# Linear attention on eight cores: Wq's scale taken before z of tile 8, the gated output bias added before q, its two rows loaded before emb_W

## The chip, the cores and the metric

The kernel runs on 8 cores of one Trainium2 chip (cores 0 to 3 are one die, 4 to 7 the other). All run the same program, on their own data. The metric is the device time of the slowest core, in microseconds (us), from one launch. Engines are named as in the profile: PE is TensorE, DVE VectorE, ACT ScalarE, POOL GpSimd, SP the engine that issues most DMAs.

## The reference

```python
def _L0_cond_ref(x, emb, gate_msa, norm_g, norm_b, Wq, bq, Wk, bk, Wv, bv, emb_W, emb_b, sn_g, sn_b, out_W, out_b):
    H = 16
    ...
    B, T, D = x.shape            # 2, 2048, 512
    dh = D // H
    xn = layer_norm(x, norm_g, norm_b)
    q = (xn @ Wq + bq).reshape(B, T, H, dh)
    k = (xn @ Wk + bk).reshape(B, T, H, dh)
    v = (xn @ Wv + bv).reshape(B, T, H, dh)
    q = jax.nn.softmax(q, axis=-1)
    k = jax.nn.softmax(k, axis=1)
    ctx = jnp.einsum('bnhd,bnhl->bhdl', k, v)
    y = jnp.einsum('bnhd,bhdl->bnhl', q, ctx).reshape(B, T, D)
    emb_out = jax.nn.silu(emb) @ emb_W + emb_b
    scale, shift = jnp.split(emb_out, 2, axis=-1)
    h = layer_norm(y, sn_g, sn_b) * (1.0 + scale) + shift
    h = jax.nn.silu(h) @ out_W + out_b
    return x + gate_msa * h
```

## The kernel before

Four cores share one batch entry. Each core computes k for all 2048 tokens of its batch (16 token tiles of 128), but q, y and the output only for its own 512 tokens (the first four tiles, kept in `x_own`). No core talks to another.

The large products are made of pairs of fp16 numbers. A matrix is scaled by a power of two so that it fits fp16, its rounded value is the high part, and what is left is the low part; a product is high x high + high x low + low x high. The scale of a weight comes from its largest magnitude: `size_part` (DVE reduces each row), `size_weight` and DVE's `spread_size` (a diagonal matrix), PE's `spread_size(n)` (a product with ones that spreads the numbers over partitions), `power_of_size` and `scale_weight` (DVE). With the scale there, ACT writes the high part of Wq (`high_weight_q`) and DVE the low one (`low_weight(wq, ...)`).

The stages on PE are:

1. `bias_k(i)`, the product of norm_b with Wk, `turn_z` (transposes of z's first tiles), `warming_products` (128x128 products of the identity whose result isn't used), and `first_group_k`, k of the first four tiles.
2. `product_k(h, j)` for groups h = 1 to 3 of four tiles and column blocks j = 0 to 3, 12 matmuls of 512 columns each. After (3, 1) stands `spread_bias(0)`, which spreads the bias row of q; it waits for `t_bias_ready`, the sum that DVE makes in `sum_bias(0, raw_b)` from Wq's rows and norm_b.
3. `product_q(t)` for the four own tiles, 12 matmuls each, into PSUM banks 0 and 1 in turn; DVE's `keep_q(t)` takes q out.
4. `product_g`, z transposed times exp(k), 192 matmuls of 512 columns; between them `turn_q(0)`, `turn_q(1)`, the product with emb_W's sum (`t_emb`), `spread_bias(1)` and `spread_size(2)`.
5. `product_ctx`, `turn_q(2)`, `product_y`, the normalisation of y and its transposes (`turn_step`), and the output product (`out_high`, `out_low`).

Beside that, z is made per tile by ACT (`make_z`, the exact value), DVE (`high_z`, the fp16 part) and POOL (`low_z`, the rest); POOL also makes the inverse standard deviations (`root_x`, for y `root_y`). ACT evaluates exp(k) (`exp_k`), DVE takes its column maxima first (`column_max(h, j)`, at h = 3 also `finish_max`) and its low part after (`low_e`). exp(k) is transposed by DMA, which SP issues as the parts come ready.

Nothing schedules this: each engine's order is the order in which its block is written, and engines meet at semaphores. DVE's block in the k stage is a loop over (h, j) with extra work hung on certain (h, j); ACT's is a written list. POOL does `low_z` of tile 15, then waits for q; after `normalise_q` it runs `gate_residual`, which multiplies out_b's row by the gate's row (`gob_row`, `gate_row`) and adds it to `x_own`, and then `scale_value_weight`. emb_W comes in two halves (`emb_parts`): the front one into `raw_c`, whose place exp(k)'s halves take later, the back one into `raw_a`, where Wk was.

## Time and profile before

| | us |
|---|---|
| median of 3 runs (lowest, highest) | 154.57 (154.39, 171.57) |
| profiled execution, its device time | 154.08 |
| its span, slowest core (core 4) | 152.3 |
| spans of the eight cores | 148.3 to 152.3 |
| PE busy on core 4 | 137.4 (90%) |
| DVE busy | 116.2 (76%) |
| ACT busy | 71.2 (47%) |
| POOL busy | 66.8 (44%) |

The span runs from a core's first instruction to its last; the device time of the same execution is 1.8 us longer. PE is busy for 90% of the span, but a busy PE may run at the lower of two clocks, so its busy time is not all work. The profile's times are from the start of the span of the core that is named.

### The profile page before, as it was taken

The numbers are of one execution on the slowest core, as the hardware profiler recorded it, in microseconds if no ns is written. First come the engines' busy times: TensorE is split into PE (matmuls) and PEld (weight loads), VectorE is DVE, ScalarE is ACT, GpSimd is POOL, SyncE is SP. The second block draws the span as 40 slices with busy tenths as digits, with TensorE's granted clock in tenths as the row PEclk, the third lists the DMA queues.
The fourth block names the chain that finished last, engine by engine and source line by source line (L and its number), as shares of the span: only waits on it lengthen the run. The fifth ranks groups of instructions, "written<-read, shape, count | busy, mean of one in ns | idle before, by whom it ended". The sixth has DMA issues, their size and how long they took to land.

```text
span 152.3 us, 2186 instructions; the slowest of 8 cores (148.3 to 152.3 us)
## 1 busy us (share of the span) xinstructions
PE 137.4 (90%) x761; PEld 79.5 (52%) x761; DVE 116.2 (76%) x233; ACT 71.2 (47%) x123; POOL 66.8 (44%) x87
## 2 busy tenths in 40 slices
PE   0399999899999993899999999999999999978992
PEld 0388889754444441334344444456444567864541
DVE  0589999179899289957798999999994381687692
ACT  3046319794491641049958890109205411158600
POOL 4264795998690000000066993995891000072000
PEclk9999999999999999569999999999999999999999
DMA  3999930956999997432746709640382000000026
GB/s 114 205 330 302 291 145 15 258 149 132 160 278 223 228 327 168 170 127 52 138 78 129 138 0 66 122 92 0 71 167 40 4 0 0 0 0 0 4 79 197
DMA packets 32526, 19.03 MB, mean 125 GB/s; under 512 B 27875, under 2 KB 28163, under 8 KB 32516
## 3 DMA queue, kind: packets, MB, share of 16 engines
q1 hardware_dynamic: 32464, 18.88, 52.5%
q8 instruction: 6, 0.10, 0.3%
q14 instruction: 4, 0.03, 0.1%
q10 hardware_dynamic: 52, 0.02, 0.1%
HBM read 11.03 MB, written 1.05 MB: 79 GB/s over the span
## 4 chain that ended last, share of the span: by engine, by line
PE 56%; DVE 18%; POOL 9%; issue 6%; DMA 5%; ACT 3%; SPq 2%; DVEq 0%; POOLq 0%
PE ps L1065 27%; PE ps L986 7%; DMA x_own<-in_x 5%; PE ps L1014 5%; DVE k_max L642 4%; PE ps L1203 4%; POOL z L330 3%; DVE z L628 3%; PE ps L1188 3%; POOL root L385 3%; DVE bn L619 2%; PE ps L1165 2%; PE ps L1096 2%; DVE wq L759 2%; PE ps L1251 2%
## 5 line engine op out<-in xcount | busy, mean ns | idle before, releaser
L1065 PE MATMUL ps<-zT,z 128*128 128x512 f16 x192 | 42.4, 379 | 0.0
L1014 PE MATMUL ps<-zT,wk 128*128 128x512 f16 (+1 forms) x208 | 41.1, 358 | 0.0
L1014 PEld LDWEIGHTS ps<-zT,wk 128*128 128x128 f16 x208 | 20.8, 101 | 20.0 <-issue 4.0
L1065 PEld LDWEIGHTS ps<-zT,z 128*128 128x128 f16 x192 | 18.7, 98 | 21.5
L330 POOL TENSOR_TENSOR z<-z_sb,z 128x512 f16<-128x512 f32 x16 | 19.0, 1214 | 4.4 <-ACT z_sb L446 4.4
L342 POOL TENSOR_TENSOR x_ring<-x_ring,q_max 128x512 f32<-128x512 f32 x4 | 5.3, 1330 | 33.0 <-DVE q_max L708 33.0
L661 DVE TENSOR_TENSOR raw_c<-z_sb,raw_c 128x512 f16<-128x512 f32 x16 | 15.6, 997 | 1.5 <-ACT raw_c L495 1.3
L473 ACT ACTIVATE kT<-ps,inv_k 128x512 f32<-128x512 f32 x16 | 10.7, 680 | 8.0 <-PE ps L1014 8.0
L642 DVE TENSOR_REDUCE k_max<-kT 128x1 f32<-128x512 f32 x16 | 10.5, 676 | 5.2 <-ACT kT L473 5.1
L490 ACT ACTIVATE z_sb<-kT,m_neg 128x512 f32<-128x512 f32 x16 | 11.4, 710 | 5.9 <-DVE m_neg L655 5.9
L495 ACT ACTIVATE raw_c<-z_sb 128x512 f16<-128x512 f32 x16 | 10.1, 630 | 6.5 <-DMA zT<-raw_c 6.0
L628 DVE TENSOR_SCALAR z<-x_ring,mv,root 128x512 f16<-128x512 f32 x12 | 8.2, 728 | 4.8 <-POOL root L385 4.8
L446 ACT ACTIVATE z_sb<-x_ring,nmr,root 128x512 f32<-128x512 f32 x12 | 9.0, 808 | 4.4 <-POOL nmr L389 4.4
L986 PE MATMUL ps<-wq,zT 128*128 128x512 f16 x48 | 10.7, 379 | 0.0
L468 ACT ACTIVATE zT<-ps 128x1024 f16<-128x1024 f16 x6 | 6.0, 1021 | 8.7 <-PE ps L998 8.7
L425 POOL TENSOR_SCALAR y_half_v<-y_mv 128x1 f32<-128x1 f32 (+1 forms) x3 | 0.7, 235 | 19.2 <-DVE y_mv L925 19.2
L373 POOL TENSOR_SCALAR wv<-wv,cols 128x512 f32<-128x512 f32 x4 | 7.7, 1946 | 2.2 <-DVE t_bias L674 2.2
L1007 PE MATMUL ps<-cols,raw_a 128*128 128x1 f32 x32 | 6.8, 322 | 1.5 <-DVE cols L768 1.5
L986 PEld LDWEIGHTS ps<-wq,zT 128*128 128x128 f16 x48 | 4.6, 98 | 6.0 <-DVE x_ring L703 0.5
L619 DVE BATCH_NORM_STATS2 bn<-x_ring 128x6 f32<-128x512 f32 x12 | 7.6, 678 | 0.0
L1007 PEld LDWEIGHTS ps<-cols,raw_a 128*128 128x128 f32 x32 | 6.7, 296 | 1.7 <-DVE cols L768 1.6
L503 ACT ACTIVATE x_ring<-ps 128x512 f32<-128x512 f32 x4 | 2.3, 596 | 11.1 <-PE ps L1075 11.1
(128 smaller groups left out, 218.2 us busy)
## 6 DMA issues: line engine op xcount, KB each, us to landing
x_ring<-in_x SPq DMA_DIRECT2D x6, 512.0 KB, 10.3
raw_a<-in_Wk SPq DMA_DIRECT2D x4, 256.0 KB, 6.4
raw_b<-in_Wq SPq DMA_DIRECT2D x1, 1024.0 KB, 14.8
raw_c<-in_emb_W SPq DMA_DIRECT2D x1, 1024.0 KB, 6.9
wv<-in_Wv SPq DMA_DIRECT2D x1, 1024.0 KB, 6.6
raw_a<-in_emb_W SPq DMA_DIRECT2D x1, 1024.0 KB, 8.8
raw_b<-in_out_W SPq DMA_DIRECT2D x1, 1024.0 KB, 6.5
out_own<-z_sb SPq DMA_DIRECT2D x3, 256.0 KB, 3.0
```

Of the source, the lines that this page charges most:

```text
L330: pool.tensor_tensor(zl[:, t, :], z_sb[:, t // 2 % 2, t % 2, :], zh[:, t, :], ALU.subtract).then_inc(S["zl_ready"], 1)
L473: act.activation(kT[:, j, h * W:(h + 1) * W], ps[:, K_BANK + j, :], ACT.Identity, scale=inv_k[:, 0:1]).then_inc(S["k_ready"], 1)
L490: act.activation(ek[:, n % ES, :], kT[:, j, h * W:(h + 1) * W], ACT.Exp, bias=m_neg[:, j:j + 1], accum_out=s_part[:, j, h:h + 1]).then_inc ...
L495: act.activation(eT[:, n % ES, 0, :], ek[:, n % ES, :], ACT.Copy).then_inc(S["eh_ready"], 1)
L619: dve.bn_stats(bn6[:, t % TG, :], x_of(g)[:, u, :]).then_inc(S["x_stats"], 1)
L628: dve.tensor_scalar(zh[:, t, :], x_of(g)[:, t % 2, :], mv[:, t, 0:1], root[:, t:t + 1], ALU.subtract, ALU.mult).then_inc(S["zh_ready"], 1)
L642: dve.tensor_reduce(k_max[:, j, h:h + 1], kT[:, j, h * W:(h + 1) * W], AX.X, ALU.max).then_inc(S["kmax_done"], 1)
L661: dve.tensor_tensor(eT[:, n % ES, 1, :], ek[:, n % ES, :], eT[:, n % ES, 0, :], ALU.subtract).then_inc(S["el_ready"], 1)
L986: last = pe.matmul(ps[:, bank, :], part(j), w[:, s, j, :], start=(n == 0), stop=(n == 3 * C - 1))
L1007: last = pe.matmul(ps[:, BIAS_BANK, j:j + 1], raw_a[:, i, j * P:(j + 1) * P], cols[:, NB + i:NB + i + 1], start=(i == 0 and j == 0), stop= ...
L1014: last = pe.matmul(ps[:, K_BANK + j, first:end], wk[:, s, i, j * P:(j + 1) * P], zT[:, zT_slot(h), sz, i, first:end], start=(begins and i ...
L1065: last = pe.matmul(ps[:, G_BANK + c, :], z[:, t, c * P:(c + 1) * P], e[:, s, t % TG, :], start=(t == 0 and n == 0), stop=(t == 2 * NP - 1 ...
```

## The change

Seven edits of order, and no change in what is computed:

- DVE takes Wq's magnitude (`size_part(raw_b, 0, C)`, `size_weight(1, True)`) directly ahead of `high_z(4)` (z of tile 8) and its scale behind it; they stood at (1, 0), (1, 1) and (2, 1) of the loop. PE's `spread_size(1)` moves from behind product (2, 1) into `first_group_k`. ACT writes Wq's high part behind `keep_k(1, 0)`, not behind `keep_k(2, 1)`. DVE's `low_weight(wq, ...)` moves from (2, 2) to (1, 1), and `sum_bias(0, raw_b)` from (2, 3) to (2, 0).
- emb_W goes through `raw_a` in both halves. `sum_emb_front` moves on DVE from (2, 3) to behind `low_e(3)`; SP issues the front half behind z's transposes and the back half behind the fourth transpose of exp(k), where it waits for `emb_front_summed`. ACT's first `exp_k` no longer waits for it.
- POOL runs `gate_residual` ahead of `sub_q_max`; the gate's and the bias's row are issued ahead of emb_W and Wv, not behind them.
- `product_q(2)` writes to the bias bank and waits for `bias_ready`, not for `keep_q(0)`; `product_q(3)` waits for `keep_q(0)`, not for `keep_q(1)`.
- In PE's first stage `turn_z(1)` stands ahead of `spread_size(0)`, the warming products are 12 in a row (before: four ahead of each of the four parts of `bias_k(2)`), and `bias_k(2)` and `bias_k(3)` move behind `turn_z(3)` and behind the first group's block 1. `pair_stats(3)` moves behind Wk's low part on DVE.
- At the end `turn_q(3)` stands ahead of `product_y(0)`.
- y's first tile is normalised by DVE (`normalise_first`, subtract the mean, then multiply by the root, without POOL's two steps for the product of mean and root), directly behind its statistics; its second by ACT behind the second `silu`. Before, ACT had the first and DVE the second, behind all four statistics.

```diff
@@ SP @@
-                elif t == 3 * TG - 1:
-                    sp.dma_start(emb_parts[0], chunked(emb_W)[:, 0:C // 2, :]).then_inc(S["emb_front_in"], 16)
-
-            sp.dma_start(wv[:, :, :], chunked(Wv)).then_inc(S["wv_in"], 16)
-
+            sp.dma_start(gate_row[:, :], as_row(cond).broadcast_to([P, D])).then_inc(S["gate_in"], 16)
+            sp.dma_start(gob_row[:, :], as_row(out_b).broadcast_to([P, D])).then_inc(S["outb_in"], 16)
             sp.wait_ge(S["wk_lo"], C)
             sp.wait_ge(S["kb_done"], 1)
-            sp.dma_start(emb_parts[1], chunked(emb_W)[:, C // 2:C, :]).then_inc(S["emb_back_in"], 16)
-            sp.dma_start(gate_row[:, :], as_row(cond).broadcast_to([P, D])).then_inc(S["gate_in"], 16)
-            sp.dma_start(gob_row[:, :], as_row(out_b).broadcast_to([P, D])).then_inc(S["outb_in"], 16)
+            sp.dma_start(emb_part, chunked(emb_W)[:, 0:C // 2, :]).then_inc(S["emb_front_in"], 16)
+            sp.dma_start(wv[:, :, :], chunked(Wv)).then_inc(S["wv_in"], 16)
...
+                if n == C - 1:
+                    sp.wait_ge(S["emb_front_summed"], 1)
+                    sp.dma_start(emb_part, chunked(emb_W)[:, C // 2:C, :]).then_inc(S["emb_back_in"], 16)
@@ POOL @@
+            pool.wait_ge(S["gate_in"], 16)
+            gate_residual()
             sub_q_max(0)
...
-            pool.wait_ge(S["z_ready"], 2 * NO)
-            gate_residual()
             scale_value_weight()
@@ ACT @@
-            for j in range(C):
-                keep_k(1, j)
-                if j in (0, 1):
-                    make_z(12 + 2 * j)
-                    make_z(13 + 2 * j)
-            keep_k(2, 0)
-            keep_k(2, 1)
+            keep_k(1, 0)
             act.wait_ge(S["scale_ready"], 2)
             for i in range(C):
                 high_weight_q(i)
-            keep_k(2, 2)
-            keep_k(2, 3)
+            keep_k(1, 1)
+            make_z(12)
+            make_z(13)
...
-            normalise_y(0)
-            for j in range(C):
-                silu(0, j)
+            silu(0, 0)
+            silu(0, 1)
+            normalise_y(1)
+            silu(0, 2)
+            silu(0, 3)
@@ DVE @@
+            dve.wait_ge(S["wq_in"], 16)
+            size_part(raw_b, 0, C)
+            size_weight(1, True)
             high_z(4)
+            scale_weight(1, inv_q)
             high_z(5)
...
-                    elif (h, j) == (2, 1):
-                        scale_weight(1, inv_q)
-                    elif (h, j) == (2, 2):
+                    elif (h, j) == (1, 1):
                         low_weight(wq, raw_b, 1, S["wq_hi"], S["wq_lo"])
-                    elif (h, j) == (2, 3):
+                    elif (h, j) == (2, 0):
                         dve.wait_ge(S["bias_in"], 16)
                         sum_bias(0, raw_b)
-                        sum_emb_front()
 
             low_e(C - 1)
+            sum_emb_front()
             keep_q(0)
...
+            def normalise_first():
+                t = 0
+                dve.wait_ge(S["y_root_ready"], 1)
+                dve.tensor_scalar(n_sb[:, t, :], ps[:, y_bank(t), :], y_mv[:, t, 0:1], y_root[:, t:t + 1], ALU.subtract,
+                                  ALU.mult).then_inc(S["n_dve"], 1)
@@ PE @@
+                    if j == 1:
+                        pe.wait_ge(wk_in[3], 16)
+                        bias_k(3).then_inc(S["kb_done"], 1)
+                        turn_z(6)
+                    elif j == 2:
+                        turn_z(7)
+                        spread_size(1)
...
-                if t >= 2:
-
-                    pe.wait_ge(S["q_kept"], t - 1)
+                if t == 2:
+
+                    pe.wait_ge(S["bias_ready"], 1)
+                elif t == 3:
+
+                    pe.wait_ge(S["q_kept"], 1)
...
             turn_z(0)
+            turn_z(1)
             spread_size(0)
-            turn_z(1)
-            pe.wait_ge(wk_in[2], 16)
-            bias_k(2, warming=4)
+            warming_products(12)
             first_group_k()
...
             turn_q(2)
+            turn_q(3)
             product_y(0)
             product_y(1)
-            turn_q(3)
```

How the order of instructions changes is shown at three places, as each kernel has them; a row is a line of the program, the operation, what it writes and reads, its size and the semaphores it waits for.

DVE before, from the statistics of tile pair 5 to those of pair 6 (`silu` is silu2, `mv` and `bn` are x's statistics):

```order
L623 BN_AGGR mv<-bn 128x2 [waits x_stats] x2
L793 SCALAR_TENSOR_TENSOR silu<-silu_t,cols 128x4 [waits silu_t_ready]
L628 TENSOR_SCALAR z<-x_ring,mv,root 128x512 [waits x_root]
L628 TENSOR_SCALAR z<-x_ring,mv,root 128x512
L628 TENSOR_SCALAR z<-x_ring,mv,root 128x512 [waits x_root]
L628 TENSOR_SCALAR z<-x_ring,mv,root 128x512
L619 BN_STATS bn<-x_ring 128x6 [waits x_aggr,x_in6] x2
```

DVE after, the same stretch (`raw_b` holds Wq, `diag` is what PE's `spread_size(1)` waits for as size_diag, `norm_top` the scale that ACT waits for):

```order
L800 SCALAR_TENSOR_TENSOR silu<-silu_t,cols 128x4 [waits silu_t_ready]
L732 TENSOR_REDUCE size_c<-raw_b 128x4 [waits wq_in]
L738 TENSOR_TENSOR size_c<-size_c,cols 128x4 [waits setup_step]
L739 TENSOR_REDUCE stat<-size_c 128x1 [waits setup_step]
L727 TENSOR_SCALAR diag<-ident,stat 128x128 [waits setup_step]
L635 TENSOR_SCALAR z<-x_ring,mv,root 128x512 [waits x_root]
L635 TENSOR_SCALAR z<-x_ring,mv,root 128x512
L745 TENSOR_REDUCE size_all<-ps 128x1 [waits size_done]
L746 TENSOR_SCALAR pow<-size_all 128x1 [waits setup_step]
L748 TENSOR_SCALAR top_r<-pow 128x1 [waits setup_step]
L753 TENSOR_SCALAR norm_top<-cols,top_r 128x4 [waits setup_step]
```

All of Wq's magnitude and scale now stands around z of tile 8, where before one z followed the other.

DVE before, from Wq's low part (2, 2) to the maximum of (3, 0):

```order
L642 TENSOR_REDUCE k_max<-kT 128x1 [waits k_ready,setup_step]
L759 SCALAR_TENSOR_TENSOR wq<-raw_b,norm_top,wq 128x512 [waits wq_hi] x4
L642 TENSOR_REDUCE k_max<-kT 128x1 [waits k_ready]
L668 TENSOR_SCALAR t_bias<-raw_b,cols 128x512 [waits bias_in]
L671 SCALAR_TENSOR_TENSOR t_bias<-raw_b,cols,t_bias 128x512 [waits sum_step] x3
L674 TENSOR_TENSOR t_bias<-t_bias,bias_in_row 1x512 [waits sum_step]
L681 TENSOR_SCALAR t_emb<-raw_c,silu 128x1024 [waits emb_front_in,silu2_ready]
L684 SCALAR_TENSOR_TENSOR t_emb<-raw_c,silu,t_emb 128x1024 [waits emb_step]
L642 TENSOR_REDUCE k_max<-kT 128x1 [waits k_ready]
```

DVE after, from the maximum of (1, 1), behind which Wq's low part now stands, to those of (2, 1) to (3, 0):

```order
L649 TENSOR_REDUCE k_max<-kT 128x1 [waits k_ready]
L766 SCALAR_TENSOR_TENSOR wq<-raw_b,norm_top,wq 128x512 [waits wq_hi] x4
L649 TENSOR_REDUCE k_max<-kT 128x1 [waits k_ready] x3
L675 TENSOR_SCALAR t_bias<-raw_b,cols 128x512 [waits bias_in]
L678 SCALAR_TENSOR_TENSOR t_bias<-raw_b,cols,t_bias 128x512 [waits sum_step] x3
L681 TENSOR_TENSOR t_bias<-t_bias,bias_in_row 1x512 [waits sum_step]
L649 TENSOR_REDUCE k_max<-kT 128x1 [waits k_ready] x4
```

The low part is five column blocks earlier, the bias sum three, and emb_W's sum has left this stretch.

DVE before, at the end of the program, the statistics of y's four tiles (`y_bn`, `y_mv`), the normalised second tile (`kT` with y_root, y_nmr) and the first high part (`raw_a`):

```order
L921 BN_STATS y_bn<-ps 128x6 [waits y_done]
L925 BN_AGGR y_mv<-y_bn 128x2 [waits y_stats]
L921 BN_STATS y_bn<-ps 128x6 [waits y_done]
L925 BN_AGGR y_mv<-y_bn 128x2 [waits y_stats]
L921 BN_STATS y_bn<-ps 128x6 [waits y_done] x2
L925 BN_AGGR y_mv<-y_bn 128x2 [waits y_stats] x2
L930 TENSOR_SCALAR kT<-ps,y_root,y_nmr 128x512 [waits ystat_ready]
L942 TENSOR_SCALAR raw_a<-kT,top_r 128x128 [waits s_ready] x2
```

DVE after, the same stretch, with the first tile in the second's place:

```order
L924 BN_STATS y_bn<-ps 128x6 [waits y_done]
L928 BN_AGGR y_mv<-y_bn 128x2 [waits y_stats]
L933 TENSOR_SCALAR kT<-ps,y_mv,y_root 128x512 [waits y_root_ready]
L924 BN_STATS y_bn<-ps 128x6 [waits y_done] x2
L945 TENSOR_SCALAR raw_a<-kT,top_r 128x128 [waits s_ready]
L928 BN_AGGR y_mv<-y_bn 128x2 [waits y_stats] x2
L945 TENSOR_SCALAR raw_a<-kT,top_r 128x128 [waits s_ready]
```

The normalisation now comes ahead of the third and fourth tile's statistics, and the first high part ahead of their aggregation.

## Rows read from the trace of the kernel before

**Rows 1.** The cores: span and mean granted clock, three of eight.

```profile
core 2: 148.3 us, clock 1.000
core 3: 152.0 us, clock 0.987
core 4: 152.3 us, clock 0.978
```

**Rows 2.** PE's timeline, core 4: start us, busy us, instructions, idle time before in brackets.

```profile
47.52 0.49 PE L1080 MATMUL ps<-diag,ones 128*128 128x128 f32 x2
47.85 10.52 PE L1014 MATMUL ps<-zT,wk 128*128 128x512 f16 x48
61.39 2.07 PE L1096 MATMUL ps<-t_bias,ones 128*128 128x512 f32 x2 [3.02 <-DVE t_bias L674]
63.26 7.42 PE L1014 MATMUL ps<-zT,wk 128*128 128x512 f16 x24
```

**Rows 3.** Windows, core 4: stretch, its length, busy times per engine, granted clock, DMA.

```profile
62.00:64.00 2.00, 2.00 (x4) 0.44 (x3) 1.93 (x3) 0.00 (x0) 0.00 (x0) 0.50 0.53 188
```

**Rows 4.** PE's timeline, core 1, from the bias product on.

```profile
61.45 1.13 PE L1096 MATMUL ps<-t_bias,ones 128*128 128x512 f32 x2 [3.02 <-DVE t_bias L674]
62.41 5.34 PE L1014 MATMUL ps<-zT,wk 128*128 128x512 f16 x24
...
73.85 5.35 PE L986 MATMUL ps<-wq,zT 128*128 128x512 f16 x24 [0.91 <-DVE x_ring L703]
```

**Rows 5.** PE's timeline, core 3, the same place.

```profile
62.53 2.05 PE L1096 MATMUL ps<-t_bias,ones 128*128 128x512 f32 x2 [3.03 <-DVE t_bias L674]
64.37 6.15 PE L1014 MATMUL ps<-zT,wk 128*128 128x512 f16 x24
```

**Rows 6.** DVE's timeline, core 4, in the k stage.

```profile
30.61 1.00 DVE L628 TENSOR_SCALAR z<-x_ring,mv,root 128x512 f16<-128x512 f32 x2 [3.49 <-POOL root L385]
...
43.70 1.21 DVE L725 TENSOR_REDUCE size_c<-raw_b 128x2 f32<-128x1024 f32 x1
...
54.54 2.73 DVE L759 SCALAR_TENSOR_TENSOR wq<-raw_b,norm_top,wq 128x512 f16<-128x512 f32 x4
...
58.30 2.33 DVE L671 SCALAR_TENSOR_TENSOR t_bias<-raw_b,cols,t_bias 128x512 f32<-128x512 f32 x3
...
62.04 1.28 DVE L684 SCALAR_TENSOR_TENSOR t_emb<-raw_c,silu,t_emb 128x1024 f32<-128x1024 f32 x1
```

**Rows 7.** ACT's timeline, core 4, before z of tile 12.

```profile
40.15 1.52 ACT L446 ACTIVATE z_sb<-x_ring,nmr,root 128x512 f32<-128x512 f32 x2 [4.36 <-POOL nmr L389]
```

**Rows 8.** DVE's and POOL's timelines, core 4, beside each other in the g stage.

```profile
99.80 6.28 DVE L671 SCALAR_TENSOR_TENSOR t_bias<-wv,cols,t_bias 128x512 f32<-128x512 f32 x3
...
99.56 5.18 POOL L363 TENSOR_TENSOR x_own<-x_own,gob_row 128x1024 f32<-128x1024 f32 x2
```

**Rows 9.** DMA issues: bytes and median us to landing, the gate's row.

```profile
gate_row<-in_cond SPq DMA_DIRECT2D x1, 256.0 KB, 9.4
```

**Rows 10.** PE's timeline, core 4, in the first group.

```profile
16.36 5.25 PE L1031 MATMUL ps<-zT,wk 128*128 128x256 f16 x32
...
28.26 0.62 PE L998 MATMUL ps<-ident,z 128*128 128x128 f16 x8 [0.52 <-POOL z L330]
```

**Rows 11.** PE's timeline, core 2, the first group's start.

```profile
15.13 3.65 PE L1031 MATMUL ps<-zT,wk 128*128 128x256 f16 x32
```

**Rows 12.** DVE's timeline, core 1, `keep_q(0)`.

```profile
73.05 0.74 DVE L703 SCALAR_TENSOR_TENSOR x_ring<-ps,inv_q,qb_row 128x512 f32<-128x512 f32 x1
```

**Rows 13.** The end, core 4: PE's, DVE's and ACT's timelines.

```profile
133.16 0.60 PE L1075 MATMUL ps<-ident,x_ring 128*128 128x128 f32 x4
137.59 0.59 PE L1203 MATMUL ps<-wo,raw_a 128*128 128x512 f16 x2 [1.19 <-DVE raw_a L942]
...
136.47 0.78 DVE L930 TENSOR_SCALAR kT<-ps,y_root,y_nmr 128x512 f32<-128x512 f32 x1
...
134.91 0.78 ACT L574 ACTIVATE kT<-ps,y_nmr,y_root 128x512 f32<-128x512 f32 x1 [0.52 <-POOL y_nmr L432]
```

76 lines of the change are left out of this document (34 added, 42 removed).

## The prediction

> **What bounds the kernel now.** I read the cores first: spans of 148.3 to 152.3 us, and the longer ones have the lower clock [rows 1]. So two things must be found, what all cores lose and what only some lose. The chain of waits is PE for most of its length, and PE's timeline shows from the first group to the g stage one real hole: at 58.37 us (47.85 + 10.52) PE reaches `spread_bias(0)`, and it stands 3.02 us, released by DVE's t_bias [rows 2]. Cores 1 and 3 show the same hole, 3.02 and 3.03 us [rows 4, 5]; it is on all eight. Behind it the windows show core 4 at a granted clock of 0.50, the lower level of 1.2 GHz [rows 3], and its next 24 matmuls take 7.42 us where core 1 takes 5.34 [rows 2, 4]. Core 1 stayed at the full clock, but paid 0.91 us later, when `product_q(2)` waited for `keep_q(0)` [rows 4]; on the cores with the slow stretch DVE had caught up by then, and there is no such wait. From there to the last transposes PE is busy throughout. At the end it waits once more, 1.19 us for the first high part of silu(y) [rows 13].
>
> The time is therefore PE's stream plus these holes. What the change gives is what it takes off PE's stream; DVE, ACT and POOL matter where PE waits for them.
>
> **The hole at the bias product.** DVE ends the sum at about 61.3 because it is last in a queue: Wq's low part from 54.54 (2.73 us), a maximum, four steps of the sum, the three later ones 2.33 us [rows 6]. Afterwards it stands further ahead. I follow core 4. The size of Wq (two halves of 1.21 us, with the small steps some 3 us) goes to where DVE was idle 3.49 us ahead of z of tile 8 [rows 6], so the work behind it starts at the same time as before, within some 0.3 us. The halves leave (1, 0) and (1, 1), so that Wq's low part can begin where the first half began, 43.70 [rows 6], plus one maximum, 44.3. Its high part must be there: ACT makes it in the 4.36 us in which it was idle ahead of z of tile 12 [rows 7], at some 35 to 38 us, without cost. Low part to 47.1, or to 48.3 if POOL's `low_z` is in its way, three maxima of about 0.6 us to 48.9 or 50.1, the sum 3.5 us: ready at 52.4 to 53.6. PE wants it at about 58.2. The hole is gone with 4.6 us or more to spare: **-3.02 us** on every core.
>
> **The clock.** The five cores that fell to 1.2 GHz did so after this stand of 3 us; three did not, and no core fell after its stand of 0.91 us or 1.19 us [rows 4, 13]. With no stand here I expect no slow stretch. On core 3 the bias product then costs 1.13 instead of 2.05 and the 24 matmuls 5.34 instead of 6.15: **-0.92 and -0.81** [rows 4, 5]. On core 4 it is -0.94 and -2.08 [rows 2, 4].
>
> **What is late next.** `product_q(3)` now waits for `keep_q(0)`, and DVE has `sum_emb_front` ahead of that (2.0 us; its larger part is 1.28 [rows 6]). On core 1 keep_q(0) ended at 73.79 [rows 12], 6.2 us after k's last product (62.41 + 5.2 = 67.6) [rows 4]. The exp(k) chain ahead of it becomes some 1.3 us shorter, as the maximum of (3, 0) and the first exp no longer stand behind the sums, and emb_W's sum adds 2.0: 6.9 us. The third q product ends 7.9 us after k (three of half of 5.35 [rows 4], less the overlap). So no wait, with 1 us to spare; core 1's 0.91 us is gained, core 3's and 4's don't have it. Bound: if the chain isn't shorter, 0.3 us.
>
> **The first group.** PE's `spread_size(1)` now stands in it and needs DVE's diag, which I put at 30.3 on core 4: 27.3 (the statistics of pair 5 and silu2) + 2.3 + 0.7. PE arrives there about 29.6 and waits 0.6; the rest of the group ends at 31.9, against 31.8 before. What PE gains ahead of it (warming products without the four parts of bias_k between them, Wk's low part earlier) is lost in two waits, this one and that for z of tile 6, which was 0.52 [rows 10]. Its `spread_size(1)` leaves the stream later on, 0.33 us (47.52 to 47.85) [rows 2]. Sum: **-0.2**, with bounds of -0.6 (the diag early) and +0.7.
>
> **POOL's early addition.** `gate_residual` takes 1.7 + 5.18 us [rows 8]; POOL is idle from low_z of tile 15 to q, so on POOL it is free. It is not free for DVE: beside these very instructions the same three steps of a bias sum took 6.28 us [rows 8], where they take 2.33 alone [rows 6]. In the g stage that contention goes, and DVE gets some 5 us back, where PE doesn't wait for it anyway (it reaches `spread_bias(1)` with its sum long done), so I count nothing. In the k stage it may come: the rows are issued at some 49 us, landed 9.4 us after issue when two larger loads were ahead of them [rows 9], and will sooner now, between 52 and 58. POOL's work can then cover the tail of sum_bias(0), at most the same 5 us: 53.6 + 5 = 58.6, 0.4 us past PE's need. I count 0, bound +0.5.
>
> The Trainium skill, SBUF — State Buffer, section Who interferes with whom, says that a VectorE instruction with two SBUF inputs and a GpSimd instruction that reads SBUF exclude each other for a whole instruction, while a reduction never contends. By that rule the trace agrees for the sums (6.28 against 2.33 us), and the maxima around them would be untouched, which would leave the sum of this forecast as it is.
>
> **The end.** `turn_q(3)` (0.44 us of PE between the second and third y product [rows 13]) moves into PE's wait for ctx; the products behind it come 0.44 us sooner. The first tile's normalisation goes from ACT to DVE without POOL's two steps: ACT started it at 134.91 [rows 13], DVE will at about 134.4, so its transposes come 0.5 us sooner. DVE's normalisation of the second tile (0.78 us at 136.47 [rows 13]) no longer stands ahead of the first high part, which then waits only for silu: out at 136.7 instead of 137.4. The first output product moves from 137.59 to about 136.8. Then PE waits some 0.3 us for the second tile, which now is ACT's, behind two silus: **-0.5** in all, bounds -0.9 and 0.
>
> **The sum.** Core 3: 152.0 - 0.2 - 3.03 - 0.92 - 0.81 - 0.5 = 146.5. Core 4: 152.3 - 0.2 - 3.02 - 0.94 - 2.08 - 0.5 = 145.6. Core 5 goes like core 3. The slowest is then 146.5 instead of 152.3, -5.8 us. The profiled execution took 154.08, 1.8 over its span, which gives 148.3; the median of the runs is 0.5 higher than that execution, so 148.8, and I say **148.7 us**, 3.8% less.
>
> **Rivals.**
>
> A. *A new wait in front of PE takes part of it back.* Places: `spread_size(1)` in the first group (+0.7), the bias sum behind POOL's addition (+0.5), `product_q(3)` (+0.3), the end without gain (+0.5). For it: margins of 1 us or less in three of the four. Against: each has a bound of its own and they are not behind one another alone. Together +2.0: 150.7. With only a second stand long enough to take the clock down once on one core, 2 to 3 us more come on top, 151 to 152.5.
>
> B. *The clock falls all the same, or rises later at the start.* Core 2 does its first 32 matmuls in 3.65 us, core 4 in 5.25 [rows 10, 11], 114 and 164 ns each. I take core 2 as at the higher level throughout (the 24 of 512 columns at 5.34 us make 111 ns per 256 [rows 4]) and core 4 as partly at the lower, at twice that. The dense warming products may bring the fast pace sooner (gain hidden behind DVE's diag) or, with the gap of about 0.5 us that follows them, later. All 32 at the lower level would be 32 x 222 ns = 7.1 us, 1.9 more than core 4, of which the two waits above absorb 1.2; with the transposes behind them slow as well (+0.5) 1.2 over the forecast: 149.9.
> The Trainium skill, TensorE: Matmul & The Clock Gate, section What's actually happening, says that the slow clock is the default and activity releases it; by it the denser start would help, and the sum would stay, as DVE is late there.
>
> C. *Slower than before: emb_W's front half comes late.* It is now issued behind two rows, and DVE's queue stands at `sum_emb_front` ahead of keep_q(0), so q, SP's next four transposes of exp(k) and the g stage all wait. It decides from a landing after about 69.5 us. Price: 10 us of stand would be needed to lose more than the 5.8 gained and 3 of them would be repaid in slow clock. Issued at 49 to 50, even 9.4 us to landing [rows 9] leaves 10 us of margin. It would give 157 to 160.
>
> D. *The change doesn't do what it says*, the sum isn't ready at 58 because ACT's high part of Wq is late (its wait for scale_ready stands in front of keep_k(1, 1), and PE's group 2 behind that). Price: the hole stays in part, 151 to 154.
>
> **Chances.** The forecast, all steps with small errors, 147.3 to 150.0: 0.72. A: 0.12. B: 0.09, of which a third below 149. D: 0.05. C: 0.02. The range that leaves no more than 2 in 10 out reaches from 147.0 (the two gains at their bounds: -0.4 and -0.4 and a core 3 that gains at the clock's rise) to 151.0, which takes in A's sum. About 2% (3.1 us) is what a measurement here tells from no change: faster means under 151.5, and everything of the forecast, A's larger part and most of B is there, 0.90; within 2% 0.08; slower 0.02.
>
> **What would show it.** In the profile after: PE's bias product (L1105) with no idle time of note before it and with 1.13 us; granted clock 1.00 on all eight cores; spans within some 2.5 us of each other, the largest near 146.5; the 24 k matmuls behind it 5.34 us everywhere; `product_q` 48 in a row; an idle time of some 0.6 us at L1089 in the first group, released by DVE's diag; the three t_bias steps of sum_bias(0) between 2.3 and 6.3 us; the first output product (L1209) with a wait under 1.2 us. What would make it wrong: a stand of 2 us or more anywhere on PE after 32 us, or a clock under 1.00 behind it.

## The result and the profile after

| | kernel before | changed kernel |
|---|---|---|
| median of the launches on this chip | 154.48 us (4 launches: 153.4, 154.39, 154.57, 171.57) | 172.43 us (4 launches: 171.0, 172.33, 172.52, 172.79) |
| ratio to the kernel before, 95% interval | | 1.110 [1.099, 1.121] |

The change made the kernel slower on this chip by 11%, where 3.8% faster was forecast. The slowest core alone hides what happened. The cores of the profiled launch (171.0 us):

```profile
core 1: 146.8 us, clock 1.000
core 2: 169.1 us, clock 0.848
core 4: 147.2 us, clock 0.997
core 6: 169.2 us, clock 0.833
```

Four cores end at 147 to 149 us, near the 145.6 to 146.5 that were forecast for single cores, and four at 168 to 169 us. So it is in every launch, a fifth of 171.09 us outside the median among them: four to six cores, always in neighbouring pairs (0 and 1, 2 and 3, ...) and not always the same pairs, take 168 to 171 us at mean clocks of 0.82 to 0.85. The windows of core 6 show when it begins; those of core 2, in the second block, show a later beginning (stretch, length, busy times of PE, PEld, DVE, ACT, POOL, granted clock, DMA share, GB/s):

```profile
16.00:18.00 2.00, 2.00 (x21) 1.79 (x19) 2.00 (x7) 0.77 (x2) 1.85 (x2) 1.00 0.86 237
18.00:20.00 2.00, 2.00 (x28) 1.95 (x25) 2.00 (x3) 0.96 (x2) 1.84 (x4) 0.90 0.95 325
20.00:22.00 2.00, 1.35 (x12) 1.13 (x12) 2.00 (x4) 1.63 (x3) 1.24 (x2) 0.81 0.30 111
100.00:140.00 40.00, 40.00 (x170) 19.61 (x169) 18.98 (x41) 10.33 (x17) 8.66 (x6) 0.81 0.36 52
```

```profile
36.00:38.00 2.00, 2.00 (x11) 0.88 (x10) 2.00 (x6) 1.50 (x4) 2.00 (x2) 0.96 0.66 128
38.00:40.00 2.00, 2.00 (x9) 0.86 (x8) 2.00 (x6) 2.00 (x4) 0.06 (x2) 0.81 1.02 192
```

This is neither 1.00 nor the 0.50 of [rows 3]: a third granted clock, 0.81, entered once and held for the rest of the launch (core 2 has 0.79 from 100 to 140 us). PE was busy through the stretch in which it came. The 24 matmuls of K behind the bias product take 6.48 us on core 6 and 5.34 on core 4, as the two timelines of the same place show, core 6 first:

```profile
65.77 1.23 PE L1105 MATMUL ps<-t_bias,ones 128*128 128x512 f32 x2
66.82 6.48 PE L1015 MATMUL ps<-zT,wk 128*128 128x512 f16 x24
```

```profile
59.84 1.02 PE L1105 MATMUL ps<-t_bias,ones 128*128 128x512 f32 x2
60.69 5.34 PE L1015 MATMUL ps<-zT,wk 128*128 128x512 f16 x24
```

Neither has an idle time in front of the bias product: the stand of 3.02 us [rows 2, 4, 5] is gone, and so it is on all eight cores. What came out otherwise on core 4 is the first group, PE's timeline:

```profile
14.92 4.51 PE L1032 MATMUL ps<-zT,wk 128*128 128x256 f16 x32 [0.42 <-DVE wk L758]
...
28.26 0.62 PE L1001 MATMUL ps<-ident,z 128*128 128x128 f16 x8 [1.74 <-POOL z L333]
...
32.30 0.49 PE L1089 MATMUL ps<-diag,ones 128*128 128x128 f32 x2 [1.66 <-DVE diag L727]
```

Two waits of 1.7 us stand there. On cores 0 and 5 the clock falls to the lower level, 0.50, between 28 and 30 us, behind the first of them and ahead of the second; the other six wait there as well (0.7 us on cores 6 and 7, 1.74 on the rest) and do not fall to it. The window of core 0:

```profile
30.00:32.00 2.00, 2.00 (x14) 1.57 (x13) 1.90 (x4) 0.46 (x2) 1.76 (x5) 0.51 0.53 197
```

### The profile page after: what moved, and what is told of

Read it like the earlier page. It is cut to its first block, busy times and chain, and to the rows that moved or that the text cites. A ratio compares the mean times of both kernels' runs of the same rounds, so it can differ in the third digit from the quotient of the medians.

```text
span 169.2 us, 2173 instructions; the slowest of 8 cores (146.8 to 169.2 us)
## 1 busy us (share of the span) xinstructions
PE 155.5 (92%) x757; PEld 86.0 (51%) x757; DVE 114.0 (67%) x232; ACT 71.9 (43%) x123; POOL 64.2 (38%) x85
## 3 DMA queue, kind: packets, MB, share of 16 engines
HBM read 11.03 MB, written 1.05 MB: 71 GB/s over the span
## 4 chain that ended last, share of the span: by engine, by line
PE 79%; DVE 10%; DMA 4%; issue 2%; SPq 2%; POOL 1%; ACT 0%; DVEq 0%; ACTq 0%
PE ps L1074 30%; PE ps L1015 23%; PE ps L989 7%; DMA x_own<-in_x 4%; PE ps L1209 4%; DVE bn L626 3%; PE ps L1194 3%; PE ps L1171 3%; PE ps L1257 2%; PE ps L1216 2%; SPq L257 2%; DVE z L635 1%; PE ps L1200 1%; DVE size_c L732 1%; DVE wk L766 1%
## 5 line engine op out<-in xcount | busy, mean ns | idle before, releaser
L1074 PE MATMUL ps<-zT,z 128*128 128x512 f16 x192 | 51.4, 436 | 0.0
L1015 PE MATMUL ps<-zT,wk 128*128 128x512 f16 (+1 forms) x208 | 46.9, 396 | 0.7 <-DVE wk L766 0.7
L1074 PEld LDWEIGHTS ps<-zT,z 128*128 128x128 f16 x192 | 20.9, 109 | 28.1 <-issue 28.0
L1015 PEld LDWEIGHTS ps<-zT,wk 128*128 128x128 f16 x208 | 22.5, 109 | 24.4 <-issue 22.3
L989 PE MATMUL ps<-wq,zT 128*128 128x512 f16 x48 | 12.8, 436 | 0.0
L635 DVE TENSOR_SCALAR z<-x_ring,mv,root 128x512 f16<-128x512 f32 x12 | 9.0, 788 | 1.3 <-POOL root L388 1.2
L745 DVE TENSOR_REDUCE size_all<-ps 128x1 f32<-128x128 f32 x4 | 1.1, 282 | 11.1 <-PE ps L1089 11.1
L1209 PE MATMUL ps<-wo,raw_a 128*128 128x512 f16 x24 | 7.2, 436 | 1.0 <-DVE raw_a L945 1.0
L1008 PE MATMUL ps<-cols,raw_a 128*128 128x1 f32 x32 | 5.8, 308 | 2.3 <-DMA raw_a<-in_Wk 2.3
L587 ACT ACTIVATE kT<-ps,mod_ab 128x128 f32<-128x128 f32 (+1 forms) x12 | 5.2, 495 | 6.3 <-PE ps L1200 6.2
```

The source lines that it names most:

```text
L635: dve.tensor_scalar(zh[:, t, :], x_of(g)[:, t % 2, :], mv[:, t, 0:1], root[:, t:t + 1], ALU.subtract, ALU.mult).then_inc(S["zh_ready"], 1)
L989: last = pe.matmul(ps[:, bank, :], part(j), w[:, s, j, :], start=(n == 0), stop=(n == 3 * C - 1))
L1015: last = pe.matmul(ps[:, K_BANK + j, first:end], wk[:, s, i, j * P:(j + 1) * P], zT[:, zT_slot(h), sz, i, first:end], start=(begins and i ...
L1074: last = pe.matmul(ps[:, G_BANK + c, :], z[:, t, c * P:(c + 1) * P], e[:, s, t % TG, :], start=(t == 0 and n == 0), stop=(t == 2 * NP - 1 ...
L1209: pe.matmul(ps[:, y_bank(t), :], silu_of(0, t, j), wo[:, s, j, :], start=(j == 0 and s == 0), stop=False)
```

## The experiments

Five chips took part, B to F; A stands for the chip of the result, which may be one of them. The kernel before ran beside every experiment, and the chips fall into two kinds by it:

| chip | kernel before, median | mean clocks of its cores, in launches under 170 us | launches of it at 170 us or more |
|---|---|---|---|
| A | 154.48 us | 0.98 to 1.00 (one profile) | 1 of 4 |
| D | 154.37 | 0.977 to 1.00 | 0 of 13 |
| F | 154.38 | 0.977 to 1.00 | 3 of 9 |
| B, C, E | 157.03, 157.15, 158.38 | 0.92 to 0.99 | 0 of 17, 29, 7 |

On B, C and E every profile has 0.81, in stretches of 3 to 15 us that end again; the kernel before itself was not profiled there, but its mean clocks are lower too. On A, D and F the kernel before enters 0.81 rarely and, once there, holds it. The line is not sharp: one launch of e4 on B took 178.22 us, with the four cores of one die at mean clocks of 0.82 to 0.84.

**Chip B: the kernel again, and the start of TensorE alone.** First the changed kernel unedited.

> The changed kernel as it is, again, beside the kernel before on one chip. Theory S (the early, dense start of PE brings all cores to the fast pace at once and the limiter answers with a granted clock of 0.81 for the rest of the launch): 171 to 173 us in nearly all runs, some cores at 0.81, the others at 147 us. Theory L (it was the lot of the runs measured first, and any launch can fall into it): about as many of its launches as of the kernel before's are disturbed, and the best lie near 149 us.

Measured: 155.37 us against 157.03, eight launches from 154.12 to 157.11, none near 171. Neither theory's number; core 4 shows the other kind of 0.81:

```profile
42.00:44.00 2.00, 2.00 (x10) 0.88 (x9) 2.00 (x4) 2.00 (x4) 1.35 (x2) 0.88 0.02 4
54.00:56.00 2.00, 2.00 (x10) 0.77 (x9) 1.97 (x4) 0.69 (x1) 0.00 (x0) 0.81 0.92 281
58.00:60.00 2.00, 2.00 (x11) 0.89 (x10) 0.66 (x1) 0.02 (x1) 1.94 (x1) 1.00 0.97 328
```

Then the changed kernel with PE's old first stage, and the kernel before with the new one. A part of the first edit; `bias_k(3)` goes back too:

```diff
...
-            turn_z(1)
             spread_size(0)
-            warming_products(12)
+            turn_z(1)
+            pe.wait_ge(wk_in[2], 16)
+            bias_k(2, warming=4)
             first_group_k()
```

> The changed kernel with PE's first stage in the order of before (size product between the two transposes of z, bias_k(2) with four warming products ahead of each part, bias_k(3) ahead of Wk's low part); everything else of the change stays. Theory S: the cores come to the fast pace at 19 to 22 us again, one after the other, no 0.81 in most launches, 148 to 149.5 us. Theory H (without the stand of 3 us ahead of the bias product PE's load is too even, whatever the start): 171 us still.

> The kernel before with only PE's first stage of the changed one. Theory S: 170 us or more in most launches, with the granted clock at 0.81 on part of the cores from 17 to 40 us on. Theory H: 153 to 155 us, as before, since the stand of 3 us is there.

Measured: 154.24 us (0.982 of before) and 156.28 (0.996 [0.987, 1.004]). The old start made the changed kernel 1.1 us faster and the new one made the kernel before 0.75 us faster; both within what launches of one kernel differ by, and nothing near the 17 us in question. Theory S could not be tested on this chip.

**Chip B: the bias sum late again, beside GpSimd's early addition.** All else is as changed.

```diff
-                    elif (h, j) == (1, 1):
+                    elif (h, j) == (2, 2):
                         low_weight(wq, raw_b, 1, S["wq_hi"], S["wq_lo"])
-                    elif (h, j) == (2, 0):
+                    elif (h, j) == (2, 3):
                         dve.wait_ge(S["bias_in"], 16)
                         sum_bias(0, raw_b)
```

> The changed kernel with only Wq's low part and the bias sum back at (2, 2) and (2, 3) on DVE, so that PE stands 2 to 3 us ahead of the bias product again; the start is the new one. Theory S: as slow as the changed kernel, 171 to 174 us. Theory H: the limiter stays away, 151 to 155 us.

Measured: 162.79 us, ratio 1.037, outside both expectations: ten of eleven launches took 161.59 to 163.33 us and one 178.22, the only launch of over 168 us on B, C and E. DVE's rows on core 4, then PE's:

```profile
55.77 5.84 DVE L766 SCALAR_TENSOR_TENSOR wq<-raw_b,norm_top,wq 128x512 f16<-128x512 f32 x4
...
62.13 1.98 DVE L675 TENSOR_SCALAR t_bias<-raw_b,cols 128x512 f32<-128x512 f32 x1
64.14 2.33 DVE L678 SCALAR_TENSOR_TENSOR t_bias<-raw_b,cols,t_bias 128x512 f32<-128x512 f32 x3
```

```profile
67.23 1.73 PE L1105 MATMUL ps<-t_bias,ones 128*128 128x512 f32 x2 [4.64 <-DVE t_bias L681]
```

The rounding took 2.73 us before [rows 6], and the sum's first step 0.47 in the changed kernel. Here GpSimd's product of the rows (from 56.91) and its addition (5.44 us from 58.38) lie beside them, and the two together are 3.11 + 1.51 = 4.6 us longer, the length of PE's stand. That is the theory that chip C tests.

**Chip C: where GpSimd's addition stands.** Again the changed kernel; then with the addition behind the normalised q; then that with the sum late as well.

```diff
-            pool.wait_ge(S["gate_in"], 16)
-            gate_residual()
             sub_q_max(0)
...
             for t in range(NT):
                 normalise_q(t)
 
+            pool.wait_ge(S["gate_in"], 16)
+            gate_residual()
             scale_value_weight()
```

> The changed kernel once more, since it took 171 to 173 us in five launches and 154 to 157 in eight others. Theory L (the granted clock of 0.81 that is held to the end of a launch belongs to the chip of that hour, and falls on either kernel): on a chip that shows it, the kernel before has launches near 171 in about the same share, and on one that does not, this kernel is 1 to 4% faster than before. Theory S (the closer work of this kernel brings it on): launches of 168 to 173 us here, and fewer of them, or none, in the kernel before beside it. By my forecast of the steps alone it is 146 to 149 us on each core whose clock stays at 1.00.

> The changed kernel with GpSimd's gated output bias on x put back behind the normalised q; the early rows and the early sum of the bias stay. My prediction priced the early addition at 0 (up to +0.5 us) as long as VectorE's bias sum is done before it: then this run takes the time of the changed kernel within 0.7 us. The rival: the early addition costs VectorE time in the max of K (the two share something when both touch SBUF), and then this is 1 us or more faster; or its late place takes the time from the scaled Wv, and then this is 0.5 to 1.5 us slower.

> The changed kernel with the rounding of Wq and the bias sum back in their late places, as in e4_late_bias_sum, and GpSimd's addition put behind the normalised q too. In that run the rounding took 5.84 us in place of 3.94 and the first step of the sum 1.98 in place of 0.47 while GpSimd added, and TensorE stood 4.64 us at the bias product. Theory P (GpSimd's early addition beside them made the stand): the rounding takes 3.9 to 4.0 us again, the stand falls to 2.0 to 3.2 us, as in the kernel before, and the run is 3 to 6 us faster than e4_late_bias_sum stood to the kernel before (ratio 1.00 to 1.02 in place of 1.04). The rival (the late place alone makes the stand): it stays at 4 us or more and the ratio at 1.03 or more.

Measured beside 157.15 us for the kernel before: 157.37 (1.001 [0.996, 1.007]), which is neither theory's number, 155.97 (0.991 [0.987, 0.995]), 1.4 us under f1 and so on its rival's side, and 156.51 (0.996 [0.992, 1.000]). With the addition late the rounding and the sum are back at their old durations and PE doesn't stand at the bias product (f3, DVE's rows, then PE's, core 4):

```profile
55.09 2.73 DVE L766 SCALAR_TENSOR_TENSOR wq<-raw_b,norm_top,wq 128x512 f16<-128x512 f32 x4
...
58.85 2.33 DVE L678 SCALAR_TENSOR_TENSOR t_bias<-raw_b,cols,t_bias 128x512 f32<-128x512 f32 x3
```

```profile
61.95 1.34 PE L1105 MATMUL ps<-t_bias,ones 128*128 128x512 f32 x2
```

The sum is ready at 61.9 us here, and in e4 PE had come to the bias product at 62.6. So the addition made e4's stand: theory P. Its number for the stand, 2.0 to 3.2 us, was missed: there is none on seven cores and 0.21 us on the eighth. The stretches at 0.81 also delay PE here, so it arrives when the sum is ready. The early addition does relieve the second bias sum in the g stage (f1 first, then f2, core 4), but PE does not wait for it in either:

```profile
97.61 2.33 DVE L678 SCALAR_TENSOR_TENSOR t_bias<-wv,cols,t_bias 128x512 f32<-128x512 f32 x3
```

```profile
98.20 6.28 DVE L678 SCALAR_TENSOR_TENSOR t_bias<-wv,cols,t_bias 128x512 f32<-128x512 f32 x3
```

What made f2 1% faster than f1 no row shows as a wait; in 12 of 13 launches of f1 at least one core has a mean clock of 0.92 to 0.935, which in its profile is a third stretch at 0.81, and in f2 none of 12 launches has such a core. But f3, whose addition is late too, has them in three of 12. What spared f2 is not shown.

**Chip C: the magnitude of Wq behind z of tiles 8 and 9**, its spread behind K (1, 1), its scale at (1, 0), its rounding at (1, 2), and on ACT `keep_k(1, 1)` ahead of Wq's high part. The magnitude's part of the edit:

```diff
-            dve.wait_ge(S["wq_in"], 16)
-            size_part(raw_b, 0, C)
-            size_weight(1, True)
             high_z(4)
-            scale_weight(1, inv_q)
             high_z(5)
             pair_stats(6)
+            dve.wait_ge(S["wq_in"], 16)
+            size_part(raw_b, 0, C)
+            size_weight(1, True)
```

> The changed kernel with the magnitude of Wq taken behind z of tiles 8 and 9 instead of ahead of tile 8, its spread behind K (1, 1), its scale at K (1, 0) and its rounding at K (1, 2); the bias sum stays early. In the changed kernel TensorE waited 1.74 us for z of tile 6 on GpSimd and 1.67 us for the diagonal of the magnitude on VectorE between 26 and 32 us. If these waits are what the magnitude's early place costs, the second one is gone here (0 to 0.2 us), the run is 1.0 to 2.5 us faster than the changed kernel beside it, and the granted clock at 28 to 34 us stays at 1.00 on more cores. If z of tile 8 was late anyhow (my prediction put the first group at -0.2 us), a wait on z takes its place and the two are within 0.7 us. On the 0.81 level: theory S expects no less of it here, theory L does not care.

Measured: 159.5 us, 1.014 [1.007, 1.021], a miss. The wait for z of tile 6 stayed at 1.74 us, so it isn't the magnitude's; the diagonal's wait only moved, and two new ones came (PE, core 0):

```profile
38.82 0.49 PE L1089 MATMUL ps<-diag,ones 128*128 128x128 f32 x2 [1.36 <-DVE diag L727]
...
50.99 5.35 PE L1016 MATMUL ps<-zT,wk 128*128 128x512 f16 x24 [1.32 <-ACT kT L478]
58.63 5.34 PE L1016 MATMUL ps<-zT,wk 128*128 128x512 f16 x24 [2.29 <-DMA zT<-z]
```

But no core was at 0.81 between 40 and 56 us here, where all eight of f1 entered it at 41 to 43 us. Two of the three waits above lie in or just ahead of that stretch. That made theory D: pauses keep the level away.

**Chip D: pauses, zeros, and the old start.** The kernel before itself came first.

> The kernel before itself, for a profile of it on a chip where the granted clock of 0.81 comes in stretches. Theory D (the level comes where TensorE has worked without a pause for some ten us at full rate on the cores; what the changed kernel wins at the bias product it pays back in more or longer stretches): the cores show fewer or shorter stretches than those of f1_after_third (there 13 to 20 us of them before 100 us), none that begins within the pause at the bias product, and a mean clock 0.005 to 0.02 higher. Theory L (a matter of chip and hour alone): the same stretches at the same instants as in the changed kernel.

Measured: 154.0 us. D turned out to be of the held kind, so this profile has no 0.81 at all and can't tell the two; it gives the starts below. Then the pauses:

```diff
-                pe.wait_ge(S["k_ready"], C * (h - 1) + j + 1)
+                pe.wait_ge(S["k_ready"], C * h if j == 0 else C * (h - 1) + j + 1)
```

> The changed kernel with one edit on TensorE: the first product of each K group from the second on waits until all four banks of the group before are kept, a pause of 1.0 to 1.4 us by the row of f4 (1.32 us for kT). Theory D: the first stretch at 0.81 does not begin at 40 to 44 us on any core but behind 65 us, as in f4, whose pauses of 1.36, 1.32 and 2.29 us stood there; the three pauses cost 3 to 4 us and the spared stretch gives 2 to 3 back, so 0 to 2 us slower than the changed kernel where the level comes in stretches, and 15 us or more faster where it is held to the end. Theory L: the stretch begins at 40 to 44 us all the same and the run is 3 to 4 us slower.

Measured: 175.38 us, 1.135 [1.129, 1.140], and all eight launches have one or two pairs of cores at 0.83, while the kernel before had none in 13 on this chip. The pauses are 0.87 us long and not 1.0 to 1.4, the first stands at 34.3 us, and core 0 had fallen by 20 us (its windows, then PE's row behind the first pause):

```profile
18.00:20.00 2.00, 2.00 (x28) 1.97 (x26) 2.00 (x3) 1.06 (x2) 1.84 (x4) 0.95 0.91 315
20.00:22.00 2.00, 1.22 (x10) 0.98 (x10) 2.00 (x4) 1.64 (x3) 1.13 (x2) 0.81 0.47 178
```

```profile
35.19 12.77 PE L1015 MATMUL ps<-zT,wk 128*128 128x512 f16 x48 [0.87 <-ACT kT L478]
```

Pauses of this length are no remedy: three of them do not end the level once it is held. Whether longer ones would, or pauses ahead of 18 us, no run tests. Chance of chip and hour (theory L) becomes unlikely: eight launches of eight against none of 13 on one chip. Next, weights of zero, which leave out the content of K and q but no instruction:

```diff
-                dve.tensor_scalar(norm_top[:, n, :], cols[:, NG:NG + C], top_r[:, n:n + 1], None,
-                                  ALU.mult).then_inc(S["scale_ready"], 1)
+                dve.tensor_scalar(norm_top[:, n, :], cols[:, NG:NG + C], top_r[:, n:n + 1], 0.0, ALU.mult,
+                                  ALU.mult).then_inc(S["scale_ready"], 1)
```

> The changed kernel with the scales of Wk and Wq multiplied by zero, so that every weight in the products of K and q is zero and K and q are only their biases; it leaves out those products' content, no instruction. Theory D in the form of a current limit (what counts is the switching in the array): no stretch at 0.81 between 32 and 76 us, where K and q are, on any core, and 2 to 5 us faster than the changed kernel. If what counts is only that matmuls are issued without a pause: stretches at 40 to 44 us as in the changed kernel, and the same time within 1 us.

Measured: 150.94 us, 0.979 [0.975, 0.982], six launches from 150.13 to 151.78, all clocks from 0.975 to 1.00; cores 2 and 3 did their first products in 3.70 and 3.86 us and kept their clock. At the place where g2's core 0 fell, PE is as busy and the clock stays (core 1):

```profile
18.00:20.00 2.00, 2.00 (x29) 1.91 (x27) 2.00 (x5) 0.56 (x1) 1.84 (x3) 1.00 0.96 305
20.00:22.00 2.00, 1.11 (x11) 0.99 (x11) 2.00 (x4) 1.64 (x3) 1.63 (x3) 1.00 0.39 147
```

TensorE issues the same instructions in g2 and g3 up to g2's first pause at 34 us, and g2 falls ahead of it. What differs is the data in the array. The changed kernel itself was not run on D; g3 says that without the third level its order of work takes 151 us. Last, the old start with the addition late:

> The changed kernel with TensorE's first stage of the kernel before (as in e2_old_start, 0.982 of before) and GpSimd's addition behind the normalised q (as in f2_gate_addition_late, 0.991 where the changed kernel stood at 1.001). If the two are separate costs, 0.970 to 0.980 of the kernel before, about 153 us; if both only shift how long the clock stands at 0.81, 0.98 to 0.99. A launch at 168 us or more would show that neither the early start nor the addition is what brings the held level on.

Measured: 150.35 us, 0.975 [0.971, 0.978]: five launches from 150.09 to 151.25 and one of 171.73 with cores 4 and 5 at 0.83. As expected beforehand, such a launch shows that the level comes without the new start and without the early addition too; the four such launches of the kernel before say the same. What is left to compare is how often each kernel falls. The profiled launch has clocks of 0.998 to 1.00 on all eight cores and spans of 147.5 to 148.5 us.

**Chip E: the start once more, and no warming products.** A repeat of the changed kernel, of e2 and of e3, and the changed kernel without the warming products:

```diff
             spread_size(0)
-            warming_products(12)
             first_group_k()
```

> The changed kernel, unedited, once more. Theory M (two kinds of chip: on one the level of 0.81 comes in stretches for every kernel, on the other it is entered once, on pairs of cores, and held; there it is TensorE's early start at full pace, by 15 us on all cores, that brings it on): on a chip where the kernel before takes 154 us with mean clocks of 0.978 to 1.00, this kernel takes 170 to 173 us in all or nearly all launches; on a chip where it takes 156 to 158 us at 0.92 to 0.97, 155 to 158 us. Theory L (chance of chip and hour): no such tie.

> The changed kernel with TensorE's first stage of the kernel before, GpSimd's addition early as in the change. Theory M on a chip of the held kind: 150 to 152 us in most launches, at most one in four near 171; so the start alone decides and GpSimd's late addition in g4 did not. The rival (the addition's place is what spared g4): 170 us or more here too. On a chip of the other kind 0.98 of the kernel before, as in e2.

> The kernel before with only the changed kernel's first stage of TensorE. Theory M on a chip of the held kind: 168 to 176 us in most launches, though nothing else is changed, and the first 32 products end by 19 us on most cores. The rival (it takes the whole change, the missing hole at the bias product above all): 153 to 155 us. On a chip of the other kind 0.99 to 1.00, as in e3.

> The changed kernel without the 12 warming products ahead of the first group of K (they have no part in the result), all else as in the change. Theory M: if without them TensorE comes to full pace only at 18 us or later on most cores (first 32 products in 4.5 us or more in place of 3.65), the held level does not come, or on fewer launches, and it takes 150 to 153 us on a chip of the held kind; if the first 32 products are at full pace all the same, 170 to 173 us. On a chip of the other kind within 1 us of the changed kernel.

Measured beside 158.38 us: 157.6 (0.995), 156.76 (0.990), 156.88 (0.991) and 155.48 (0.982). E is a chip of the stretches, as theory M then says: no launch of 168 us or more in 22. Without the warming products the first 32 products took 4.9 to 6.6 us, and the run was 2.1 us under the changed kernel, where within 1 us was expected.

**Chip F: of the held kind again.**

> The kernel before with only the changed kernel's first stage of TensorE, for a chip of the held kind. Theory M: 168 to 176 us in most launches there, with the level of 0.81 entered at 18 to 40 us on pairs of cores, though nothing else of the change is in it. The rival (it takes the whole change): 153 to 155 us. On a chip where the level comes in stretches 0.98 to 1.00 of the kernel before, as in the two runs of it so far.

> The changed kernel without the 12 warming products, for a chip of the held kind. Theory M: 170 to 173 us if the first 32 products still take 3.65 us on most cores; 150 to 152 us if they take 4.5 us or more. On a chip where the level comes in stretches 0.98 of the kernel before, as in h4.

Measured beside 154.38 us for the kernel before, which has three launches of nine at 170 to 173 us here: i1 173.63 us, seven launches of seven from 172.06 to 174.0; i2 170.91, six of seven from 170.12 to 171.88 and one of 150.64. In i1 all else is the kernel before, the stand at the bias product too. So the new first stage is enough by itself to bring the level on, in seven launches of seven against three of nine. Its first products on core 3, which never was at 0.81, and on core 4, which lost it at 19 us:

```profile
15.11 4.25 PE L1029 MATMUL ps<-zT,wk 128*128 128x256 f16 x32 [0.48 <-DVE wk L751]
```

```profile
14.73 3.65 PE L1029 MATMUL ps<-zT,wk 128*128 128x256 f16 x32 [0.90 <-DVE wk L751]
...
18.22 1.08 PE L998 MATMUL ps<-ident,z 128*128 128x128 f16 x16
```

The granted clock of the first 18 us reads 1.00 in the windows of all eight cores in all these profiles, at either pace. That a start is at the slower pace is read from the products alone: 6 to 8 end in a microsecond, where 12 do at full pace.

The same split stands in the three profiles with the new start and full weights on A, D and F (the changed kernel, g2, i1). Four pairs of cores did these 32 products in 3.65 to 3.98 us on both cores, and all four fell at 19 to 20 us. In the other eight pairs the later core took 4.25 us or more, that is, came to full pace later: one of these fell at 20 us and one at 38. It was found in the profiles and not forecast. In the two profiles of the kernel before no pair had both under 4.6 us, and none fell. In i2 the first products were slow on all cores (4.95 to 6.36 us), and none fell at 20; but one pair fell at 37 (core 2, PE's row and a window):

```profile
14.68 5.64 PE L1032 MATMUL ps<-zT,wk 128*128 128x256 f16 x32 [1.88 <-DVE wk L758]
```

```profile
36.00:38.00 2.00, 2.00 (x11) 0.84 (x9) 2.00 (x6) 1.51 (x3) 1.92 (x2) 0.91 1.97 159
```

Theory M had said 150 to 152 us for i2, and six launches of seven took 170 or more: this is its miss. Its held cores have mean clocks of 0.838 to 0.855, as the cores that fell at 37 us in the changed kernel's profile have, and i1's have 0.821 to 0.834, as those that fell at 19. So the early full pace seems to set how early the level comes, and not whether. Which part of the new first stage brings it on no run settles.

Over all launches on A, D and F with full weights, the new first stage with its warming products fell in 20 of 20 (the changed kernel, g2, i1), without them in 6 of 7 (i2), and the old first stage in 5 of 32 (the kernel before, g4). The experiment that is missing is the changed kernel with only the start taken back, on a chip of the held kind. g4 differs from it in GpSimd's addition and the product ahead of it, which begin no sooner than 55.3 us in any profile with the early place, while every entry into the held level seen in a profile came by 38 us.

## Why the prediction was wrong

**The step that failed** is "The clock. [...] With no stand here I expect no slow stretch." Behind the bias product it holds for the level of 0.50: on the four cores without 0.81 the clock is 1.00 from 38 us up to the last matmuls. But I took 1.00 and 0.50 for all there is, and asked of a slow clock only which pause brings it. The runs showed a third level that comes while TensorE is busy, that the new first stage brings on (7 launches of 7 in i1, 3 of 9 of the kernel before beside it) and weights of zero keep away, and its size: 169.2 us on core 6 for 146.8 on core 1, 22.4 us, four times the 5.8 us of the whole gain. Why busy work under the new first stage brings it on is open: full pace on both cores of a pair went with the falls at 20 us, but i2 fell without it. Rival B named the place, the start, and even the mechanism's edge (the dense warming products may bring the fast pace sooner), and counted this as a gain.

The Trainium skill, TensorE: Matmul & The Clock Gate, section Seeing it yourself, states a limit on the peak current that takes a whole die to 13/16 of the clock, and that it depends on the data, so that zeros do not bring it on. I drew on this page for rival B and left that rule out. The trace agrees on the level (0.81) and g3 on the zeros (150.94 us). It differs on the extent: here pairs of cores are at 0.81 while others of the same die stay at 1.00 (cores 0, 1, 4 and 5 in the changed kernel's profile), and on A, D and F all eight cores of the kernel before run dense matmuls without it in 22 of 26 launches.

**The hole**, -3.02: right, on all eight cores. The sum ends at 55.3 on core 4 of the changed kernel, 1.7 us behind the forecast 52.4 to 53.6 and inside the bound of 58.6; PE arrives at 59.8, 1.7 later than forecast too. The forecast margin of 4.6 us came out because the two errors cancel, which is luck.

**The clock behind the hole**, -0.94 and -2.08 on core 4: right, the bias product 1.02 and the 24 products 5.34 us.

**What is late next**: right, `product_q` is 48 in a row (10.52 us, on core 4 10.70) without a wait on the cores at full clock.

**The first group**, -0.2, bounds -0.6 and +0.7: wrong by 1.7 us. The wait at `spread_size(1)` is 1.66 for 0.6 forecast, since DVE's diag is there at 32.2 and not at 30.3; that for z of tile 6 is 1.74 for 0.52 [rows 10]. PE reaches the bias product at 59.84 on core 4, 1.5 later than the 58.37 of before and 1.8 later if the spread's 0.33 is taken off. PE starts the first 32 products 1.4 us sooner, but z of tile 6 comes at 28.26 as before [rows 10], so that this is lost in POOL's wait, and DVE's comes on top. And cores 0 and 5 fell to 0.50 behind the first of the two waits: rival A's "second stand" is the nearest to it, some 1.8 us on core 5 (148.6 for core 1's 146.8).

**POOL's early addition**, 0: right for the wait at the bias product as long as the sum is early, which e4 shows from the other side (4.64 us of stand when it isn't). In the changed kernel POOL begins at 57.4 us or later, behind the sum's end on every core. It meets the steps behind the sum instead; PE does not wait for them. One of these, then the same step without POOL beside it (core 4, DVE):

```profile
62.70 2.73 DVE L668 TENSOR_TENSOR raw_c<-z_sb,raw_c 128x512 f16<-128x512 f32 x1
...
66.77 0.68 DVE L668 TENSOR_TENSOR raw_c<-z_sb,raw_c 128x512 f16<-128x512 f32 x1
```

On chip C the late place was 1% better, which I had not expected, and whose cause stays open.

**The end**, -0.5: right. From the second pair of q's transposes to the end core 0 takes 21.64 us (125.26 to 146.9), core 4 before 22.17 (130.13 to 152.3).

**The sum** on core 4: -3.02 - 1.05 - 2.08 + 1.5 - 0.5 = -5.2, measured 152.3 - 147.2 = 5.1; forecast 145.6. Where no core fell to 0.81, such launches took 150.64 (i2) and 150.13 to 151.78 (g3), 1.5 to 3 above the forecast, of which the first group is 1.7. Chance: I gave slower 0.02, all on emb_W (rival C), which never stood late.

The kernel before owes its 154 us to its old first stage, since the new one alone makes it 173.63 (i1). In each of its two profiles one core of eight did the first 32 products in 3.65 us and the other seven in 4.61 to 6.11.

## What to carry to other kernels

A kernel on all cores whose clock reads 1.00 may lose it by an edit that only orders TensorE's first stage anew (154 to 173.6 us in i1): look at each core's span and clock, not the slowest core's time, and time such a change on several chips. Here the part that gave time (the early sum, the early Wq) did not need the part that cost it (the first stage): with the old first stage, and the addition late as well, g4 took 0.975 of before in five launches of six. And it is worth looking at what GpSimd does beside a VectorE step that TensorE is about to wait for: here it cost 4.64 us as soon as the sum was late.

## What the runs showed of the hardware

- A third granted clock of TensorE, 0.81, with 24 matmuls of 512 columns in 6.48 us for 5.34. It is granted to pairs of cores: both cores of a pair enter within 1 us of each other.
- It depends on the chip: on A, D and F held to the end (launches of 170 to 176 us), on B, C and E in stretches that end by themselves, none in twelve profiles longer than 15.4 us and many of just 15.3; the kernel before has medians of 157 to 158 us there and its slowest pair a mean clock of 0.92 to 0.96. One launch on B (e4, 178.22 us) is an exception.
- It depends on the data: the same instructions with zero weights, none in six launches; with real ones, on the same chip, eight of eight.
- On chip C pauses of 1.36 us at 38 and 1.32 us at 50 us went with the level's absence between 40 and 56 us (f4, one profile); on D pauses of 0.87 us did not end it once it was held (g2).
- VectorE's steps are longer beside GpSimd's product and addition: four roundings 5.84 for 2.73 us, three steps of a bias sum 6.28 for 2.33.
